# A decoder layer on eight cores: another order of loads, splits and first projections in the opening

## The diff under test

The first loads become tile 0, tile 1, Q and K weights in one transfer, tiles 2 and 3 in one transfer, V weights; the host lays the tokens out with the partition first, so that both joint transfers read longer rows. VectorE splits the own tiles before it takes the statistics of tiles 2 and 3, and each tile's statistics become one serial chain. GpSimd splits K's weights before the roots of tiles 2 and 3, and V's after the last norm. TensorE projects the own half of Q, K and V first, part by part as the splits come (high by high first), and turns tiles 2 and 3 between K and V; the other half of K and Q is last. The own half of Q has a bank and semaphores of its own and is copied out early, and the other half is copied after K.

```diff
@@ -155,14 +156,16 @@
         turn_ps = [score_ps[0], score_ps[1], score_ps[2], out_ps[0]]
         read_ps = [k_ps, vc_ps]
         rrow_ps, lg_ps = score_ps[1], q_ps
+        q_own_ps, q_rest_ps = out_ps[1], out_ps[0]
+        own, rest = slice(0, OWN), slice(OWN, SQ)
 
         Y_PIECES = [(0, slice(0, D), k_ps[:, :]), (1, slice(0, D // 2), vc_ps[:, 0:D // 2]),
                     (1, slice(D // 2, D), score_ps[1][:, 0:D // 2])]
         ms_ps = [q_ps, k_ps]
         eT_ps = [score_ps[2], q_ps]
 
-        x_loaded = [sem(f"x_loaded{t}") for t in range(NT)]
-        w_first_loaded = [sem(f"w_first_loaded{c}") for c in range(3)]
+        x_loaded = [sem(f"x_loaded{t}") for t in range(NT - 1)]
+        w_first_loaded = {Q: sem("w_first_qk_loaded"), V: sem("w_first_v_loaded")}
         w_loaded = [sem(f"w_loaded{i}") for i in range(2)]
         wo_loaded = [sem(f"wo_loaded{i}") for i in range(2)]
         W_loaded = sem("W_loaded")
...
@@ -261,7 +267,7 @@
         def wait_weights(eng, h, c):
 
             if h == 0:
-                eng.wait_ge(w_first_loaded[c], 16)
+                eng.wait_ge(w_first_loaded[V if c == V else Q], 16)
             else:
                 eng.wait_ge(w_loaded[h % 2], 16 * ((h + 1) // 2 if h % 2 else h // 2))
 
...
@@ -278,12 +284,13 @@
 
         @block.sync
         def _(sp):
-            def load_tokens(t):
-                sp.dma_start(x_rows[:, t], A_x[t * P:(t + 1) * P, :]).then_inc(x_loaded[t], 16)
-
-            def load_first(c):
-                sp.dma_start(w_raw[:, 0, c], A_wqkv[0, :, c].rearrange("p k d -> p (k d)"))\
-                    .then_inc(w_first_loaded[c], 16)
+            def load_tokens(first, last):
+                sp.dma_start(x_rows[:, first:last + 1], A_x[:, first:last + 1]).then_inc(x_loaded[first], 16)
+
+            def load_first(first, last):
+                sp.dma_start(w_raw[:, 0, first:last + 1].rearrange("p c n -> p (c n)"),
+                             A_wqkv[0, :, first:last + 1].rearrange("p c k d -> p (c k d)"))\
+                    .then_inc(w_first_loaded[first], 16)
 
             def load_weights(h):
                 sp.dma_start(w_raw[:, h % 2].rearrange("p c n -> p (c n)"),
...
@@ -292,12 +299,11 @@
             def load_out_weights(h):
                 sp.dma_start(wo_raw[:, h % 2], A_wo[h]).then_inc(wo_loaded[h % 2], 16)
 
-            for t in range(NT - 1):
-                load_tokens(t)
-            load_first(Q)
-            load_tokens(NT - 1)
-            load_first(K)
-            load_first(V)
+            load_tokens(0, 0)
+            load_tokens(1, 1)
+            load_first(Q, K)
+            load_tokens(2, 3)
+            load_first(V, V)
             load_weights(1)
             load_out_weights(0)
             load_out_weights(1)
...
@@ -381,12 +387,18 @@
                 nc.gpsimd.tensor_tensor(dst, src, minus_half[:, 0:src.shape[1]], ALU.pow).then_inc(done, 1)
 
             link(nc.gpsimd.memset(minus_half[:, :], -0.5))
-            for t in range(NT):
+            def first_root(t):
                 pool.wait_ge(var_ready, t + 1)
                 inverse_roots(rstd[:, t:t + 1], var_eps[:, t:t + 1], rstd_ready)
-                if t == 1:
-                    w_low(0, Q)
+
+            first_root(0)
+            first_root(1)
+            w_low(0, Q)
             w_low(0, K)
+            first_root(2)
+            first_root(3)
+
+            pool.wait_ge(xn_ready, NT)
             w_low(0, V)
             for c in range(3):
                 w_low(1, c)
...
@@ -443,18 +455,11 @@
                                 lambda f: xT[:, f, k, at], k == 0, k == NK - 1)
                 return mm
 
-            def project_high(c, dst, at):
-
-                pe.wait_ge(w_split, c + 1)
+            def first_part(c, dst, at, fw, fx, start, stop):
+
                 for k in range(NK):
-                    for f in (HI, LO):
-                        nc.tensor.matmul(dst, w_sp[:, 0, f, c, k * DH:(k + 1) * DH], xT[:, HI, k, at],
-                                         start=(k == 0 and f == HI), stop=False)
-
-            def project_low(c, dst, at):
-                for k in range(NK):
-                    mm = nc.tensor.matmul(dst, w_sp[:, 0, HI, c, k * DH:(k + 1) * DH], xT[:, LO, k, at],
-                                          start=False, stop=(k == NK - 1))
+                    mm = nc.tensor.matmul(dst, w_sp[:, 0, fw, c, k * DH:(k + 1) * DH], xT[:, fx, k, at],
+                                          start=start and k == 0, stop=stop and k == NK - 1)
                 return mm
 
             def scores(h, t):
...
@@ -462,8 +467,11 @@
                     return nc.tensor.matmul(score_bank(h, t)[:, :], qk[:, h % 2, 0, fq, t * P:(t + 1) * P],
                                             qk[:, h % 2, 1, fk, :], start=start, stop=stop)
 
+                if h == 0 and t < NTO:
+                    pe.wait_ge(q_own_split, 1)
+                elif t == 0 or h == 0:
+                    pe.wait_ge(q_split, h + 1)
                 if t == 0:
-                    pe.wait_ge(q_split, h + 1)
                     pe.wait_ge(k_hi, h + 1)
 
                 if not (h == LAST and t == NT - 1):
...
@@ -520,22 +528,32 @@
             first_turn(0)
             first_turn(1)
             keep_warm(vc_ps, 3)
-            own, rest = slice(0, OWN), slice(OWN, SQ)
-
 
             pe.wait_ge(x_hi, NTO)
-            project_high(Q, q_ps[:, own], own)
+            pe.wait_ge(w_hi, Q + 1)
+            first_part(Q, q_own_ps[:, 0:OWN], own, HI, HI, True, False)
+            pe.wait_ge(w_split, Q + 1)
+            first_part(Q, q_own_ps[:, 0:OWN], own, LO, HI, False, False)
+            pe.wait_ge(w_hi, K + 1)
+            first_part(K, k_ps[:, own], own, HI, HI, True, False)
+            pe.wait_ge(x_split, NTO)
+            first_part(Q, q_own_ps[:, 0:OWN], own, HI, LO, False, True).then_inc(q_own_proj, 1)
+            first_part(K, k_ps[:, own], own, HI, LO, False, False)
+            pe.wait_ge(w_split, K + 1)
+            first_part(K, k_ps[:, own], own, LO, HI, False, True)
             first_turn(2)
             first_turn(3)
-            pe.wait_ge(x_split, NTO)
-            project_low(Q, q_ps[:, own], own)
-            project(K, 0, k_ps[:, own], own)
+            pe.wait_ge(w_hi, V + 1)
+            first_part(V, v_ps, own, HI, HI, True, False)
+            first_part(V, v_ps, own, HI, LO, False, False)
+            pe.wait_ge(w_split, V + 1)
+            first_part(V, v_ps, own, LO, HI, False, True).then_inc(v_proj, 1)
             pe.wait_ge(x_hi, NT)
-            project_high(Q, q_ps[:, rest], rest)
+            first_part(K, k_ps[:, rest], rest, HI, HI, True, False)
+            first_part(K, k_ps[:, rest], rest, LO, HI, False, False)
             pe.wait_ge(x_split, NT)
-            project_low(Q, q_ps[:, rest], rest).then_inc(q_proj, 1)
-            project(K, 0, k_ps[:, rest], rest).then_inc(k_proj, 1)
-            project(V, 0, v_ps, own).then_inc(v_proj, 1)
+            first_part(K, k_ps[:, rest], rest, HI, LO, False, True).then_inc(k_proj, 1)
+            project(Q, 0, q_rest_ps[:, 0:OWN], rest).then_inc(q_proj, 1)
 
             def next_values(h):
 
...
@@ -738,13 +756,17 @@
             x_high(1)
             w_high(0, K)
             w_high(0, V)
+            act.wait_ge(q_own_proj, 1)
+            nc.scalar.activation(qk[:, 0, 0, HI, own], q_own_ps[:, 0:OWN], ACT.Copy, scale=SCALE).then_inc(q_own_hi, 1)
             x_high(2)
             x_high(3)
-            for c in range(3):
-                w_high(1, c)
-            q_high(0)
+            w_high(1, Q)
+            copy_values(0)
             k_high(0)
-            copy_values(0)
+            w_high(1, K)
+            act.wait_ge(q_proj, 1)
+            nc.scalar.activation(qk[:, 0, 0, HI, rest], q_rest_ps[:, 0:OWN], ACT.Copy, scale=SCALE).then_inc(q_hi, 1)
+            w_high(1, V)
             for h in range(LAST):
                 ahead = h + 2 < NH
                 exponentials(h, 0)
...
@@ -833,15 +855,9 @@
                 join()
 
             def first_statistics(t):
-                dve.wait_ge(x_loaded[t], 16)
-                return mark(nc.vector.bn_stats(bn[:, t], x_rows[:, t]))
-
-            def first_moments(t, statistics):
-                join(statistics)
-                return mark(nc.vector.bn_aggr(mv[:, t], bn[:, t]))
-
-            def first_variance(t, moments):
-                join(moments)
+                dve.wait_ge(x_loaded[min(t, 2)], 16)
+                link(nc.vector.bn_stats(bn[:, t], x_rows[:, t]))
+                link(nc.vector.bn_aggr(mv[:, t], bn[:, t]))
                 nc.vector.tensor_scalar(var_eps[:, t:t + 1], mv[:, t, 1:2], EPS, None, ALU.add).then_inc(var_ready, 1)
 
             def first_norm(t):
...
@@ -927,24 +943,27 @@
                 nc.vector.tensor_scalar(pen[:, :], pen[:, :], valid[:, :], None, ALU.mult).then_inc(consts_ready, 1)
 
 
-            stats = [first_statistics(t) for t in range(NTO)]
```

(38 more changed lines are left out.)

## The program it belongs to

```python
def _layernorm(x, axis=-1, eps=1e-05):
    m = jnp.mean(x, axis=axis, keepdims=True)
    v = jnp.var(x, axis=axis, keepdims=True)
    return (x - m) / jnp.sqrt(v + eps)
...
        qkv = jnp.einsum('bsh,hf->bsf', x, w_qkv)
...
        scores = jnp.einsum('bhqd,bhkd->bhqk', q, k) / jnp.sqrt(jnp.float32(D_HEAD))
        probs = jax.nn.softmax(scores, axis=-1)
        values = jnp.einsum('bhqk,bhkd->bhkd', probs, v)
        values = values.transpose(0, 2, 1, 3).reshape(b, s, N_HEADS * D_HEAD)
        out = jnp.einsum('bsf,fh->bsh', values, w_o)
...
    x = x + _L0_attn_ref(_layernorm(x, axis=-1), L0_attn_w_qkv, L0_attn_w_o)
    x = x + _L0_xattn_ref(_layernorm(x, axis=-1), ctx_2048, mask_BxS2_bk0)
    x = x + _L0_ffn_ref(_layernorm(x, axis=-1), L0_ffn_W, L0_ffn_bias, L0_ffn_rw1, L0_ffn_rb1, L0_ffn_rw2, L0_ffn_rb2, L0_ffn_A, L0_ffn_B, L0_ffn_gates)
```

## The kernel as it stood

| what | value |
|---|---|
| time before, median of 3 | 229.09 us |
| span of the profiled execution, slowest core | 227.9 us |
| spans of the eight cores | 226.9 to 227.9 us |
| TensorE busy | 218.7 us, 96% of the span |
| VectorE, ScalarE, GpSimd busy | 143.3, 120.8, 138.8 us |
| TensorE busy from 0 to 5, 5 to 10, 10 to 15, 15 to 20 us | 3.59, 3.24, 3.06, 5.00 us |
| the DMA engines' busy share in those stretches | 0.57, 0.97, 0.72, 0.45 |
| granted TensorE clock of this core | 1.000 |

### One profiled run, no edit

How to read it: one execution, slowest core, us unless ns; L and a number is a source line. 1 busy time by engine, 2 the same in 40 slices (tenths; PEclk the granted TensorE clock), 3 DMA queues, 4 the chain that set the end, 5 groups by cost and what they waited for, 6 DMA issues and landing times.

```text
span 227.9 us, 4334 instructions; the slowest of 8 cores (226.9 to 227.9 us)
## 1 busy us (share of the span) xinstructions
PE 218.7 (96%) x1114; PEld 180.9 (79%) x1114; DVE 143.3 (63%) x323; ACT 120.8 (53%) x274; POOL 138.8 (61%) x148
## 2 busy tenths in 40 slices
PE   7489999999999999999999999999999999998995
PEld 6379888888887888888888888888888887775984
DVE  2574667475778685647474747474747476467572
ACT  2353856464626775747474747474747454245210
POOL 1484476767675797887878787878787834010500
PEclk9999999999999999999999999999999999999999
DMA  6945102493626150505050505050501010000002
GB/s 142 294 126 196 74 1 92 152 325 85 227 91 197 66 184 3 183 1 185 4 185 0 187 0 185 0 190 0 184 0 49 0 47 1 0 1 3 0 1 95
DMA packets 7321, 21.42 MB, mean 94 GB/s; under 512 B 1344, under 2 KB 1728, under 8 KB 7168
## 3 DMA queue, kind: packets, MB, share of 16 engines
q1 hardware_dynamic: 7296, 21.13, 28.6%
HBM read 20.61 MB, written 0.52 MB: 93 GB/s over the span
## 4 chain that ended last, share of the span: by engine, by line
PE 87%; DVE 4%; DMA 3%; issue 2%; ACT 1%; SPq 1%; POOL 1%; DVEq 0%; ACTq 0%; POOLq 0%
PE score_ps L462 19%; PE k_ps L427 7%; PE k_ps L426 7%; PE k_ps L428 7%; PE q_ps L427 6%; PE q_ps L426 6%; PE q_ps L428 6%; PE vc_ps L428 3%; PE vc_ps L427 3%; PE vc_ps L426 3%; DMA x_rows<-in_x 3%; PE out_ps L426 3%; PE out_ps L428 3%; PE out_ps L427 3%; PE score_ps L623 2%
## 5 line engine op out<-in xcount | busy, mean ns | idle before, releaser
L354 POOL TENSOR_TENSOR w_sp<-w_raw,w_sp 128x512 fp32r<-128x512 f32 x48 | 63.9, 1338 | 12.9 <-ACT w_sp L698 12.8
L871 DVE TENSOR_REDUCE negm<-score_ps 128x1 f32<-128x512 f32 x63 | 43.2, 691 | 36.9 <-PE score_ps L462 36.7
L732 ACT ACTIVATE E<-score_ps,negm 128x512 f32<-128x512 f32 x63 | 43.2, 688 | 28.1 <-DVE negm L871 28.1
L462 PE MATMUL score_ps<-qk 128*128 128x512 f32 x189 | 49.4, 395 | 0.3 <-ACT E L732 0.3
L462 PEld LDWEIGHTS score_ps<-qk 128*128 128x128 f32 x189 | 34.1, 188 | 8.3 <-issue 1.8
L698 ACT ACTIVATE w_sp<-w_raw 128x512 fp32r<-128x512 f32 x48 | 29.6, 623 | 8.5 <-DMA w_raw<-in_wqkv 8.5
L890 DVE SCALAR_TENSOR_TENSOR acc<-E,rz,acc 128x256 f32<-128x256 f32 x45 | 26.2, 582 | 7.8 <-DVE rz L878 7.8
L427 PE MATMUL k_ps<-xT,w_sp 128*128 128x512 f32 (+1 forms) x68 | 26.0, 382 | 0.0
L351 POOL TENSOR_TENSOR acc_sp<-acc,ones 128x256 fp32r<-128x256 f32 x15 | 9.2, 614 | 27.6 <-DVE acc L890 27.6
L426 PE MATMUL k_ps<-xT,w_sp 128*128 128x512 f32 (+1 forms) x68 | 26.0, 382 | 0.0
L428 PE MATMUL k_ps<-xT,w_sp 128*128 128x512 f32 (+1 forms) x68 | 25.9, 381 | 0.0
(11 more groups left out here) (199 smaller groups left out, 413.1 us busy)
## 6 DMA issues: line engine op xcount, KB each, us to landing
w_raw<-in_wqkv SPq DMA_DIRECT2D x15, 768.0 KB, 5.8
wo_raw<-in_wo SPq DMA_DIRECT2D x16, 256.0 KB, 3.8
x_rows<-in_x SPq DMA_DIRECT2D x4, 256.0 KB, 4.0
W_raw<-in_WT SPq DMA_DIRECT2D x1, 1024.0 KB, 6.8
w_raw<-in_wqkv SPq DMA_DIRECT2D x3, 256.0 KB, 7.1
xaw_raw<-in_xaw SPq DMA_DIRECT2D x1, 640.0 KB, 6.4
BT_raw<-in_BT SPq DMA_DIRECT2D x1, 512.0 KB, 6.1
bias_b<-in_bias SPq DMA_DIRECT2D x1, 256.0 KB, 5.9
```

The lines of the kernel that those rows point to most:

```text
L354: return nc.gpsimd.tensor_tensor(dst, src, hi.bitcast(fp32), ALU.subtract)
L462: return nc.tensor.matmul(score_bank(h, t)[:, :], qk[:, h % 2, 0, fq, t * P:(t + 1) * P], qk[:, h % 2, 1, fk, :], start=start, stop=stop)
L732: nc.scalar.activation(E[:, h % 2, t], score_bank(h, t)[:, :], ACT.Exp, bias=negm[:, h % 2, t:t + 1], accum_out=zsum[:, h % 2, t:t + 1])\
L871: nc.vector.tensor_reduce(negm[:, h % 2, t:t + 1], score_bank(h, t)[:, :], AX.X, ALU.max, negate=True).then_inc(max_ready, 1)
```

## On the chip

The kernel now needs 1.3% more time.

The changed kernel took 232.38 us (median of 4); the ratio to the kernel before is 1.0127, with a 95% interval of 1.010 to 1.0154. That is some 3 us slower, where 228.3 us was forecast. In some executions of any of these kernels the cores of a die are granted a lower clock and the time is longer, and such executions are left out of every time and ratio here. The slowest core's span grew from 227.9 to 230.8 us.

A forecast was written before the change was run, and what follows sets the result against it. TensorE was taken to bound the kernel from 14 us, so only an earlier start of the first scores could help: 20.1 us against 20.86, 0.8 us earlier. Sum: 229.1 - 0.8 = 228.3 us, likely range 227.5 to 229.6 us.

The forecast's parts named there:

- the sum: Whole kernel: scores start near 20.1 us against 20.86, 0.8 us earlier, so 229.1 - 0.8 = 228.3 us.
- the own high halves end near 10.6 us: Opening, own tokens' split: if the joint Q/K transfer lands at about 9.0 us, high halves end near 10.6 us.
- its way to slower: Opening loads: Q/K transfer lands near 10.5 us instead of 9.0, tile 3 is turned near 17.3 us, kernel takes 229.8 us.
- removes neither matmuls nor bytes: Whole change: it takes away no matmuls and no bytes; no size of its own.
- The steps behind the loads: Opening: tile 3 turned about 15.8 us, 1.1 us later; 36 matmuls behind it instead of 52; scores 0.8 us earlier.

## Afterwards

### Why the prediction was wrong

**The cause of the loss is the tokens' layout in memory, and the prediction had no term for it.** Its forecast was 228.3 us, 0.8 us faster, in a range of 227.5 to 229.6 us; the kernel took 232.4 us. The host's new layout (partition first) was meant only to give longer rows to a joint transfer, and no step of the sum mentions it. For the two own tiles, which come alone and first, the layout turns a contiguous 256 KB into 128 rows of 2 KB at a pitch of 8 KB. Put alone into the kernel before, the layout raised the time from 229.9 to 232.6 and 233.3 us. With the layout taken out of the change and all else of it kept, the kernel took 229.1 us, 0.9965 of the kernel before (0.9951 to 0.9978). With the layout kept and only the pitch made 10 KB instead of 8, it took 229.4 us. The changed kernel itself took 232.4 us, and 232.2 us on the chip of the other runs.

**How it reaches the end.** While the own tiles loaded, the queue moved 51 to 184 GB/s instead of up to 384. The statistics of tile 1 started at 8.79 us on the slowest core, where those of tiles 0 and 1 had been one stretch from 3.97 to 5.26 us. Norm, turn and high half follow, so the first projection started at 13.6 us in the median of the cores instead of 10.5, and the first scores at 22.9 instead of 19.7. From first projection to first scores it took 9.3 to 9.5 us, about as before (8.8 to 9.5), and behind the scores TensorE is full (busy 158.5 of the 159 us from 21 to 180 us), so on the slowest core all of the delay reached the end but 0.5 us. On that core the start is 3.3 us later, and two things that only follow from the late tile are in it: the norm of tile 1 took 1.41 us instead of 0.55, behind GpSimd's split of the Q weights, and the turn of that tile took 1.09 us instead of 0.63, at half the clock. Neither was there on the slowest core of the kernel with the old layout and all else of the change.

**The step "the own high halves end near 10.6 us".** This is the one that failed. By it, ScalarE would have written the high parts of a core's own two token tiles by 10.6 us. It was worked out from the landing of the Q and K weights alone, with the own tiles taken as landed as before. It also left out that TensorE had waited for these tiles already: 1.76 us before its first turn, on the slowest core of the kernel before. The weights did not land at 9.0 but at 10.1 us on the slowest core, and the prediction had named their lateness as its way to slower (10.5 us, and 229.8 us in all, which its own range of up to 229.6 us did not reach). Yet the last to come was the second token tile, whose high half ended at 14.4 us. The way named for the loss was a late load, but the wrong one, at a quarter of its size: 0.7 us against 3.

**The step "removes neither matmuls nor bytes".** True, and it misled: on the slowest cores the first 540 KB or so took 5.2 us where some 570 KB had taken 2.0 us, only because of how the bytes lie. The layout change was a change of the load's speed, and none of the rows that the prediction reads from the kernel before measures the new pattern.

**The steps behind the loads held.** They say that tile 3, the last token tile, is turned 1.1 us later than before, that fewer matmuls stand behind that turn, and that the scores start 0.8 us earlier for it. In the kernel with the old layout and all else of the change, on its slowest core, tile 3 was turned by 16.0 us (forecast 15.8) and the scores started at 20.3 us (forecast 20.1), and the gain was 0.8 us, as summed. But the sum held in part by luck. In the median of the cores the scores start no earlier (19.73 against 19.66 us). Only the slowest core is better there, by 0.6 us and not 0.8, and it stood on another chip. Another 0.6 us was won behind the first scores: 206.4 us from there to the end instead of 207.0. Of this the traces show 0.3 us in a pair of score tiles near 30 us (1.55 us instead of 1.84) and 0.3 us in a shorter wait in the tail; why either is shorter was not tested.

**The transfers' sizes and order.** The prediction gave them no gain of their own and a late Q/K transfer as the main danger. With the old layout they did neither good nor harm: with the old loads throughout and the engines' new orders the kernel took 229.0 us, against 229.1 with the new transfers. The Trainium skill (DMA: Bandwidth & Descriptors, section Bandwidth) advises to batch transfers to at least a megabyte for three quarters of the peak rate or more. The joint transfers here are only half of that, and the gain from joining 256 KB pieces into 512 KB is not to be seen in the time.

**The clock.** The forecast left it at full. In the changed kernel it fell to half on all eight cores, for a few microseconds somewhere between 8 and 18 us, behind the waits for the late tiles. With more filling matmuls ahead of the wait it stayed full on three cores. On one of them the way from the statistics of tile 1 to the first projection was 0.6 us shorter, but the time did not fall (232.7 against 232.2 us), and the slowest core still had half the clock. So the clock isn't the main cause, and what a full clock on every core would save stays unmeasured.

**What stays open.** A pitch of 8 KB is slow and one of 10 KB is not; how the pitch slows the load isn't shown. Only these two were tried, and the padding also made the token array a quarter longer, so it isn't ruled out that the array's place in memory plays a part. Nor is the pitch enough by itself: with the layout alone, the queue moved 15 to 215 GB/s until some 540 KB, about the first two tiles, had gone, and 271 to 440 GB/s from there on, although the third tile, at the same pitch, comes next. So in these traces it is slow only at the start, when all eight cores begin together. That the cores then meet in the same part of the memory is a guess that no run here tested. The Trainium skill (DMA: Bandwidth & Descriptors, section Latency and other measured facts) reports lower rates for row pitches at large powers of two, from 207 GB/s at 512 KB down to 103 at 4 and 8 MB; 4 KB of padding on a pitch of 4 MB brought back 214 GB/s, and it names aliasing of the memory's channels as an inference. The runs here show a loss of the same kind at a far smaller pitch, cured by 2 KB of padding.

### What to carry to other kernels

When a change touches how the host lays out an input, cost the load itself: write down the length and the pitch of each row that each transfer reads, and distrust a pitch that no trace has shown to be fast (here 8 KB was slow and 10 KB was not), above all in the first loads, where nothing hides them. If partition-first is wanted for longer rows, pad the pitch or keep what comes first contiguous. And before working out a chain from one input's landing, list every input that it joins and when each lands.

### What the runs showed of the hardware

- The same 512 KB of tokens, in the same 2 KB rows, were complete only at 7.0 to 8.9 us on the cores of the changed kernel (two executions), with a pitch of 8 KB. They were there by 6.0 us on every core at 10 KB, and by 5.7 us where each tile was contiguous. On the changed kernel's slowest core the DMA engines' busy share was 0.77 from 4 to 6 us while they moved 77 GB/s, and 0.96 from 8 to 10 us at 344 GB/s, so a high share is no sign of a good rate.
- VectorE's norm of a tile took 0.55 us alone. It took 1.41 to 1.57 us on the four cores of the changed kernel where GpSimd's split of the Q weights had begun before it or within 0.02 us of it (on the slowest core the split ran from 10.92 us and the norm from 11.06). Where the norm began clearly first it kept its 0.55 us, and the split took 1.41 to 1.57 us instead of 1.26. A late tile also pushes work into a neighbour's way.
- On the changed kernel's slowest core a TensorE wait of 4.58 us was followed by a granted clock of 0.50 from 12 to 18 us, although the engine had work all through 14 to 18 us. The length of one wait doesn't tell it all: in the kernel before, one core was granted 0.53 from 8 to 10 us around a wait of 2.18 us that ended at 8.35 us, and another stayed at 1.00 with a wait of 2.25 us.
